# Attention kernel on one Trainium2 core: the group-norm statistics are multiplied at unit 7 of the next slot, in another PSUM bank

## The chip, the cores and the metric

The kernel runs on one core of one Trainium2 chip. The metric is the device time of one execution in microseconds (us). The engines are named as in the profile: PE (TensorE, with PEld for its weight loads), DVE (VectorE), ACT (ScalarE), POOL (GpSimd), SP (SyncE, which issues most of the DMAs).

## The reference

The input `x` is 8 images of 256 channels and 32 by 32 pixels in float32. Two layers run one after the other. Each is a group norm over 32 groups (8 channels each), a projection to queries, keys and values (8 heads of 32 channels, 1024 positions), softmax attention per head, an output projection and a residual sum:

```python
xg = x.reshape(b, GROUPS, c // GROUPS, h, w)
xn = (xg - mean) * rsqrt(var + EPS) * gamma + beta
q, k, v = split(einsum('bchw,oc->bohw', xn, w_qkv) + b_qkv)
m = softmax(einsum('bhcs,bhct->bhst', q * scale, k * scale))
a = einsum('bhst,bhct->bhcs', m, v)
x = x + einsum('bchw,oc->bohw', a, w_proj) + b_proj
```

The first layer's weights and biases are larger than the second's, and the scores of both are taken less their row maximum before the exponential.

## The kernel before, in words

A block is one image in one layer, 16 in all. A block has two slots, one for each group `g` of four heads, so there are 32 slots; slot `n` belongs to block `j = n // 2` and `g = n % 2`, so that an even slot is a block's first. A slot has 64 units. Unit `u` stands for one head, one tile of 128 keys and one half of 512 queries; four units make a tile, eight tiles make a half. Every engine runs a list of instructions written out by hand and ordered by unit, and they meet through semaphores only.

In each unit PE multiplies the transposed scores (`scores_t`, L397, into the three banks `ps_t`), then whatever dense work falls on the unit, then a score tile for the row maxima of work 40 units ahead (`scores_for_max`, L424, into the three banks `ps_m`). Every eighth unit from 3 on (3, 11, 19, ...) the weighted values of two tiles follow (L445, into the one bank `ps_v`); at unit 43 and at unit 11 of the next slot the exponentials' sums follow (L464), partly from tiles in `acc` that POOL has added up. `scores_t` of a unit waits for the exponential three units back, and `scores_for_max` for the third reduction or sum before it in its ring of banks.

Dense work (`dense_at`) is done in steps of two parts, at units 6 + 8k and 9 + 8k, in the one bank `ps_d`. In an even slot steps 0 to 3 are the output projection of the block before (L488) and steps 4 to 7 query and key projections (L473); in an odd slot steps 0 to 3 are the value projection (L481) and steps 4 to 7 query and key projections. ACT empties `ps_d` to the high part one unit after the second part (L665), DVE to the low part another unit later (L746).

ACT does the exponentials (L646), copies `ps_v` to `raw` when a half is finished (`values_out`, L654, after the exponentials of units 4 and 36), and applies the group norm to `xn` in place (L678, after units 13, 17, 25 and 29 of an even slot). DVE reduces each score tile to row maxima (L728) and does the reciprocals and the PSUM reads. POOL adds tiles of exponentials (L897), six adds per half, each behind the exponentials of its tile.

The group norm of a block that comes two blocks later goes through all engines in an odd slot: DVE's statistics (L762), POOL's mean squares after the first add of the second half (`mean_square`, L857 to L862), DVE's sum over quarters (L767) at unit 51, PE's multiplication by the group matrix (`group_stats`, L496, two passes of 128x4 into `ps_d`) at unit 52, ACT's copy to `gm` (L671) after the exponential of unit 53, and POOL's seven small instructions to scale and shift (`scale_and_shift`, L876 to L882), which stand behind its fourth add of the second half. At unit 54 PE begins step 6 of the dense work in the same bank `ps_d`; that step has to wait until ACT has copied the statistics (L534).

DMA issues are all in SP's list and none of them belongs to this chain, but for the load of the block, which comes at the start of the odd slot.

Of the kernel before, what the change touches and what calls it, by code (L numbers as in the profile page):

```python
# [41 lines left out]
NH = S // HALF  # L42
BLOCKS = LAYERS * B
SLOTS = BLOCKS * CT
# [14 lines left out]
LATER = 1  # L59
# [5 lines left out]
ROWS_AT = 7  # L65
START_QK, START_LOW = 6, 2
STATS_AT = (23, 26, 28, 33)
GN_AT = 52
NORMALISE_AT = (13, 17, 25, 29)
LOOP_FROM, LOOP_SLOTS = 1, 4  # L70
LOOPS = (SLOTS - 4) // LOOP_SLOTS
# [87 lines left out]
def attention_layers(nc, x, w_qkv, w_proj, pars, bias_v, bias_proj, group_in, out):  # L159
    nc.disable_value_cache = True  # L160
    ctx = ExitStack()
    with ctx:
# [50 lines left out]
        ps_v = bank("ps_v")  # L213
        ps_d = bank("ps_d")
# [14 lines left out]
        gm_done = sem("gm_done")  # L229
# [4 lines left out]
        qkl_done = sem("qkl_done")  # L234
# [13 lines left out]
        raw_done = sem("raw_done")  # L248
# [138 lines left out]
        def _(pe):  # L387
# [40 lines left out]
            def weighted_values(s, hf, t):  # L428

                half = NH * s.n + hf  # L430

                pe.wait_ge(exp_done, HG * (NT * half + t + 1))
                if t == 0:
                    if isinstance(half, int) and half == 0:

                        pe.wait_ge(gm_done, 2)
                    else:

                        pe.wait_ge(raw_done, half)
                    if hf == 0:  # L440

                        pe.wait_ge(v_done, 4 * s.j + 4)
                for h in range(HG):
                    c = (s.g * HG + h) * HD
                    mm = pe.matmul(ps_v[HD * h:HD * (h + 1), :], v[s.v][:, t, c:c + HD],  # L445
                                   tile_of(half, t)[:, h, :], start=(t == 0), stop=(t == NT - 1))
                mm.then_inc(pv_done, 1)
# [45 lines left out]
            def group_stats(j, bank):  # L493

                pe.wait_ge(mv_summed, j + 1)
                mm = pe.matmul(bank[:, 0:2 * CT], group[:, :], channel_mv[:, :, :], start=True, stop=True)  # L496
                mm.then_inc(gm_ready, 1)

            def dense(s, u, first, has_next, has_second):

                step, part = dense_at(u)
                if step is None:
                    return
                if step < 0:
                    if has_next and not first:
                        project_qk(1 - s.g, s.v if s.g == 0 else 1 - s.v, 3, part)
                    return
                r = step % 4
                if step < 4:
                    if s.g == 0 and not first:  # L510
                        if part == 0:
                            if r == 0:

                                pe.wait_ge(qkl_done, 4 * (s.n + 1) + 4)
                            else:

                                pe.wait_ge(proj_done, 4 * (s.j - 1) + r)

                            pe.wait_ge(norm_done, NH * s.n - 1 + r // CT)
                        project_out(r, part)  # L520
                    if s.g == 1 and has_second:
                        if part == 0:
                            if r == 0:

                                pe.wait_ge(qkl_done, 4 * (s.n + 1) + 4)
                            else:

                                pe.wait_ge(v_done, 4 * (s.j + 1) + r)
                        project_v(1 - s.v, r, part)
                elif has_second:  # L530
                    if part == 0:
                        if s.g == 1 and s.n + 3 < SLOTS and step == STATS_BEFORE:

                            pe.wait_ge(gm_done, s.j + 3)  # L534
                        elif r:

                            pe.wait_ge(qkl_done, 4 * (s.n + 2) + r)
                        elif s.g == 1:

                            pe.wait_ge(v_done, 4 * (s.j + 1) + 4)  # L540
                        else:

                            pe.wait_ge(xn_done, CT * NH * (s.j + 2))
                            if not first:

                                pe.wait_ge(proj_done, 4 * s.j)
                    project_qk(s.g, 1 - s.v, r, part)
                elif not has_next and LAST_OUT <= step < LAST_OUT + CT:
                    piece = step - LAST_OUT
                    if part == 0:  # L550

                        pe.wait_ge(proj_done, 4 * s.j + piece)
                        pe.wait_ge(norm_done, NH * s.n + 1)
                    project_out(piece, part)

            def slot(s, first=False, has_next=True, has_second=True, has_third=True):
                prev = None if first else Slot(s.n - 1, s.j - (1 - s.g), (s.phase + 3) % 4)
                for u in range(UNITS):
                    scores_t(s, u, has_third)
                    dense(s, u, first, has_next, has_second)  # L560
                    if has_next or AHEAD + u < UNITS:
                        scores_for_max(s.n, s.qk, u)

                    for half in range(max(0, NH * s.n - 1), NH * s.n + 1):
                        if summed_at(half) == (s.n, u):
                            sums(half, (*range(pooled_in(half), NT), POOLED_TILES))
                    if not has_next and u == LAST_SUMS_AT:
                        sums(HALVES - 1, (*range(POOLED_END[-1], NT - 2), POOLED_TILES), last=False)
                    if u % (PV_TILES * HG) == PV_AT:
                        for done in range(u // HG - PV_TILES, u // HG):  # L570
                            if done >= 0:
                                weighted_values(s, done // NT, done % NT)
                            elif not first:
                                weighted_values(prev, NH - 1, NT + done)
                    if s.g == 1 and has_third and u == GN_AT:

                        pe.wait_ge(qkl_done, 4 * (s.n + 2) + STATS_BEFORE - 4)
                        group_stats(s.j + 2, ps_d)
                    if not has_next and u == LAST_KT0_AT:

                        pe.wait_ge(proj_done, 4 * (BLOCKS - 1) + CT)
                        pe.wait_ge(norm_done, HALVES - 2)
                        project_out(CT, 0)
                    if not has_next and u == LAST_KT0_AT + 1:
                        max_bank_free(MAX_PLACE["sums", HALVES - 1] + 1)
                        project_out(CT + 1, 0, last_bank)
# [43 lines left out]
        def _(act):  # L630
# [50 lines left out]
            def slot(s, first=False, has_next=True, has_second=True, has_third=True):  # L681
                for u in range(UNITS):
                    exp(s, u)
                    if u == PV_AT + LATER and not first:
                        values_out(NH * s.n - 1)
                    if u == PV_AT + LATER + UNITS // NH:
                        values_out(NH * s.n)
                    if s.g == 1 and has_third and u == GN_AT + LATER:
                        group_stats_out(s.j + 2, ps_d)
                    if s.g == 0 and has_second and not first and u in NORMALISE_AT:  # L690
                        normalise(s.j + 1, 1 - s.v, NORMALISE_AT.index(u))
                    step, part = dense_at(u, LATER)
                    if part == 1 and step < 0 and has_next and not first:
                        qk_high(s.n + 1, 1 - s.g, s.v if s.g == 0 else 1 - s.v, 3)
                    if part == 1 and step >= 4 and has_second:
                        qk_high(s.n + 2, s.g, 1 - s.v, step - 4)
# [22 lines left out]
        def _(dve):  # L719
# [80 lines left out]
            def slot(s, first=False, has_next=True, has_second=True, has_third=True):  # L800
                for u in range(UNITS):
# [20 lines left out]
                            divide(half, half // NH % CT, half % NH)  # L822
                    if s.g == 1 and has_third and u in STATS_AT:
                        channel_stats(s.j + 2, s.v, STATS_AT.index(u))
                    if s.g == 1 and has_third and u == GN_AT - 1:
                        add_quarters(s.j + 2)

            for part in range(CT * NH):
# [22 lines left out]
        def _(pool):  # L851
# [45 lines left out]
                pool.tensor_tensor(acc[hf][:, :, :], a[:, :, :], tile_of(half, t)[:, :, :], ALU.add).then_inc(pool_added, 1)  # L897

            def slot(s, first=False, has_next=True, has_second=True, has_third=True):
                for hf in range(NH):  # L900
                    for t in range(1, pooled_in(NH * s.n + hf)):
                        add(NH * s.n + hf, hf, t)
                        if s.g == 1 and has_third and hf == 1 and t == 1:
                            mean_square(s.j + 2)
                        if s.g == 1 and has_third and hf == 1 and t == 4:
                            scale_and_shift(s.j + 2, s.v)

            for tile, value in ((ones, 1.0), (neg_half, -0.5), (eps, EPS)):
                pool.memset(tile[:, :], value).then_inc(constants_set, 1)
# [14 lines left out]
MV_STEPS = 4  # L924
GN_STEPS = 7
LAST_OUT = 5
LAST_SUMS_AT = 59
LAST_KT0_AT = 60
STATS_BEFORE = 6
POOLED_TILES = -1  # L930

_OUT = (B, C, 32, 32)
# [40 lines left out]
```

## Time and profile before

| what | us |
|---|---|
| median of 3 runs (2107.35 to 2112.71) | 2108.15 |
| the profiled execution, its own time | 2116.79 |
| its span | 2115.0 |
| PE busy | 2080.4 (98%) |
| POOL busy | 1781.6 (84%) |
| DVE busy | 1699.9 (80%) |
| ACT busy | 1248.6 (59%) |

Busy time of PE is a union of instructions that overlap, and their ends are modelled, so the start times of successive instructions say more than durations. PEld is the weight loads of PE, which normally run beside a multiplication. A bracket behind a row of the timeline gives the idle time of the engine just before the instruction and what ended it. The times in the timeline are from the span's start.

### The profile page before, as it was taken

What the parts mean: (1) busy time and instruction counts of PE and PEld (TensorE: products, weight loads), DVE (VectorE), ACT (ScalarE), POOL (GpSimd) and SP (SyncE); (2) the same over time, 40 slices, a digit from 0 to 9 for tenths busy, and PEclk for the clock granted to TensorE, in tenths of its full rate; (3) what the DMA queues carried; (4) which work ended last, traced back from release to release, by engine and by line L of the source; (5) the groups of instructions that cost most, each with busy time, mean ns of one, the idle gap of its engine ahead of it and who ended that gap; (6) DMA issues with size and microseconds to landing.
All of it is one profiled execution on the core that took longest, in us unless ns stands there. A gap on an engine that the chain in (4) does not pass through costs nothing.

```text
span 2115.0 us, 31151 instructions
## 1 busy us (share of the span) xinstructions
PE 2080.4 (98%) x10568; PEld 1148.4 (54%) x10568; DVE 1699.9 (80%) x2896; ACT 1248.6 (59%) x2321; POOL 1781.6 (84%) x565
## 2 busy tenths in 40 slices
PE   6999999999999999999999999999999999999998
PEld 3455555555555555555555555555555555556543
DVE  4788888888888888888888888888887888888882
ACT  1456656565565665656556566565656656566554
POOL 2598888898888988988988888988889889889885
PEclk9899999999999999999999999999999999999999
DMA  4332233422234332244422334232343322433211
GB/s 125 61 88 48 59 88 81 100 56 68 59 81 101 76 77 52 58 100 101 100 40 62 86 81 100 58 73 58 75 100 81 80 50 52 100 81 81 49 32 40
DMA packets 208525, 156.40 MB, mean 74 GB/s; under 512 B 166512, under 2 KB 166640, under 8 KB 208368
## 3 DMA queue, kind: packets, MB, share of 16 engines
q1 hardware_dynamic: 207792, 152.84, 31.9%
q10 hardware_dynamic: 576, 1.57, 0.3%
q8 instruction: 85, 1.39, 0.3%
q14 instruction: 72, 0.59, 0.1%
HBM read 36.32 MB, written 16.78 MB: 25 GB/s over the span
## 4 chain that ended last, share of the span: by engine, by line
PE 93%; DVE 3%; SPq 1%; ACT 1%; issue 1%; DMA 1%; POOL 0%; ACTq 0%; DVEq 0%; POOLq 0%
PE ps_t L397 24%; PE ps_v L445 21%; PE ps_m L424 21%; PE ps_d L473 11%; PE ps_m L464 6%; PE ps_d L488 5%; PE ps_d L481 5%; DVE raw_max L728 2%; ACT pt L646 1%; SPq L304 1%; SPq L294 1%; PE ps_m L473 0%; PE ps_m L481 0%; DMA qs<-neg_max 0%; DMA par<-pars_dram 0%
## 5 line engine op out<-in xcount | busy, mean ns | idle before, releaser
L646 ACT ACTIVATE pt<-ps_t 128x512 f32<-128x512 f32 x2048 | 1122.0, 598 | 804.0 <-PE ps_t L397 796.1
L728 DVE TENSOR_REDUCE raw_max<-ps_m 128x1 f32<-128x512 f32 x2048 | 1338.1, 686 | 301.2 <-PE ps_m L424 299.0
L897 POOL TENSOR_TENSOR acc<-acc,pt 128x2048 f32<-128x2048 f32 x315 | 1441.7, 4577 | 42.9 <-ACT pt L646 1.0
L424 PE MATMUL ps_m<-ks,qs 96*128 96x512 f32 x2048 | 990.1, 484 | 7.4 <-DVE raw_max L728 5.0
L397 PE MATMUL ps_t<-qs,ks 97*128 97x512 f32 x2048 | 843.2, 413 | 1.9 <-ACT pt L646 1.1
L397 PEld LDWEIGHTS ps_t<-qs,ks 97*128 97x128 f32 x2048 | 390.1, 191 | 371.3 <-issue 224.6
L897 POOL TENSOR_TENSOR acc<-pt 128x2048 f32<-128x2048 f32 x64 | 293.0, 4579 | 238.6 <-ACT pt L646 238.6
L445 PE MATMUL ps_v<-pt,v 128*32 128x512 f32 x4096 | 492.4, 598 | 0.0
L424 PEld LDWEIGHTS ps_m<-ks,qs 96*128 96x128 f32 x2048 | 390.5, 191 | 178.6 <-DVE raw_max L728 100.9
L473 PE MATMUL ps_d<-xn,wq 128*128 128x512 f32 x500 | 263.4, 610 | 10.0 <-ACT xn L678 5.7
L445 PEld LDWEIGHTS ps_v<-pt,v 128*32 128x32 f32 x4096 | 113.6, 109 | 259.2 <-issue 183.3
L488 PE MATMUL ps_d<-att,wp 128*128 128x512 f32 x252 | 129.1, 592 | 2.0 <-DVE att L786 2.0
L481 PE MATMUL ps_d<-wq,xn 128*128 128x256 f32 x488 | 125.2, 378 | 0.0
L473 PEld LDWEIGHTS ps_d<-xn,wq 128*128 128x128 f32 x500 | 96.2, 195 | 40.3 <-issue 10.4
L481 PEld LDWEIGHTS ps_d<-wq,xn 128*128 128x128 f32 x488 | 92.3, 189 | 17.1
L775 DVE STREAM_TRANSPOSE turned<-ps_m 128x512 f32<-128x512 f32 x64 | 45.9, 717 | 40.6 <-PE ps_m L464 38.9
L464 PE MATMUL ps_m<-pt,ones 128*32 128x512 f32 x552 | 73.8, 611 | 0.2
L464 PE MATMUL ps_m<-acc,ones 128*32 128x512 f32 x512 | 66.6, 592 | 0.0
L746 DVE SCALAR_TENSOR_TENSOR stage_ql<-ps_d,par,stage_qh 128x512 fp32r<-128x512 f32 x63 | 47.3, 751 | 13.3 <-ACT stage_qh L665 13.3
L665 ACT ACTIVATE stage_qh<-ps_d,par 128x512 fp32r<-128x512 f32 x63 | 43.0, 682 | 23.5 <-DMA ks<-stage_kh 13.7
L488 PEld LDWEIGHTS ps_d<-att,wp 128*128 128x128 f32 x252 | 47.9, 191 | 14.0 <-DVE att L786 2.7
L797 DVE SCALAR_TENSOR_TENSOR res<-ps_d,bp,res 128x512 f32<-128x512 f32 x63 | 46.8, 742 | 9.2 <-PE ps_d L488 9.2
(52 smaller groups left out, 537.5 us busy)
## 6 DMA issues: line engine op xcount, KB each, us to landing
qs<-stage_qh SPq DMA_DIRECT2D x256, 128.0 KB, 2.4
ks<-stage_kh SPq DMA_DIRECT2D x248, 128.0 KB, 2.4
qs<-stage_ql SPq DMA_DIRECT2D x128, 128.0 KB, 2.5
qs<-neg_max SPq DMA_DIRECT2D x1024, 0.5 KB, 2.0
ks<-stage_kl SPq DMA_DIRECT2D x124, 128.0 KB, 2.4
xn<-x_dram SPq DMA_DIRECT2D x16, 512.0 KB, 4.6
res<-x_dram SPq DMA_DIRECT2D x16, 512.0 KB, 4.5
between<-res SPq DMA_DIRECT2D x32, 256.0 KB, 2.3
```

The costliest lines, as they stand in the source:

```text
L397: pe.matmul(ps_t[(UNITS * s.n + u) % RING][:, :], ks[s.qk][0:KROWS + 1, h, t * P:(t + 1) * P], qs[s.qk][0:KROWS + 1, h, hf * HALF:(hf + 1) ...
L424: pe.matmul(ps_m[place % RING][:, :], qs[b][0:KROWS, h, c:c + P], ks[b][0:KROWS, h, kf * HALF:(kf + 1) * HALF], start=True, stop=True).the ...
L445: mm = pe.matmul(ps_v[HD * h:HD * (h + 1), :], v[s.v][:, t, c:c + HD], tile_of(half, t)[:, h, :], start=(t == 0), stop=(t == NT - 1))
L464: mm = pe.matmul(ps_m[place % RING][HD * h:HD * (h + 1), :], ones[:, :], tile[:, h, :], start=first and k == 0, stop=last and k == len(til ...
L473: mm = pe.matmul(bank[:, :], wq[:, kt, c:c + P], xn[parity][:, kt, hf * HALF:(hf + 1) * HALF], start=(kt == 0), stop=(kt == CT - 1))
L481: mm = pe.matmul(bank[:, t * C:(t + 1) * C], xn[parity][:, kt, (2 * r + t) * P:(2 * r + t + 1) * P], wq[:, kt, 2 * C:3 * C], start=(kt == ...
L488: mm = pe.matmul(bank[:, :], wp[:, kt, ct * P:(ct + 1) * P], att[:, kt, hf * HALF:(hf + 1) * HALF], start=(kt == 0), stop=(kt == CT - 1))
L646: act.activation(tile_of(half, t)[:, h, :], ps_t[(UNITS * s.n + u) % RING][:, :], ACT.Exp, scale=SCALE).then_inc(exp_done, 1)
L728: dve.tensor_reduce(raw_max[:, e % 2, t, kf:kf + 1], ps_m[MAX_PLACE["max", UNITS * n + w] % RING][:, :], AX.X, ALU.max)\
L746: dve.scalar_tensor_tensor(out=lo[:, cols], in0=bank[:, :], scalar=par[:, parity, 4 + 2 * which + g:5 + 2 * which + g], in1=hi[:, cols].bi ...
L797: dve.scalar_tensor_tensor(out=r, in0=bank[:, :], scalar=bp[:, ct:ct + 1], in1=r, op0=ALU.add, op1=ALU.add).then_inc(proj_done, 1)
L897: pool.tensor_tensor(acc[hf][:, :, :], a[:, :, :], tile_of(half, t)[:, :, :], ALU.add).then_inc(pool_added, 1)
```

## The change

The statistics are summed by DVE at unit 60 of the odd slot in place of 51. PE multiplies them at unit 7 of the following even slot, into `ps_v`, which lies free there between the copy of one half (after unit 4) and the next half's first weighted values (unit 11). PE waits for the copy (`raw_done`) ahead of it, and the weighted values of unit 11 get a further wait, for ACT's copy of the statistics, which stands after the exponential of unit 8. POOL's scale and shift stand ahead of all adds of the even slot. Step 6 of the odd slot waits for `ps_d` as the other steps do. The number of instructions stays what it was: 14 blocks are served in this way, before by the odd slots 1 to 27, now by the even slots 2 to 28; the first two blocks have their statistics ahead of the slots as before.

```diff
-GN_AT = 52
+GN_AT = 7
+QUARTERS_AT = 60
-STATS_BEFORE = 6
@@ weighted_values, PE
                     if hf == 0:
                         pe.wait_ge(v_done, 4 * s.j + 4)
+                        if s.g == 0 and 0 < s.n < SLOTS - 2:
+                            pe.wait_ge(gm_done, s.j + 2)
@@ dense, PE
-                        if s.g == 1 and s.n + 3 < SLOTS and step == STATS_BEFORE:
-                            pe.wait_ge(gm_done, s.j + 3)
-                        elif r:
+                        if r:
                             pe.wait_ge(qkl_done, 4 * (s.n + 2) + r)
@@ slot, PE
-                    if s.g == 1 and has_third and u == GN_AT:
-                        pe.wait_ge(qkl_done, 4 * (s.n + 2) + STATS_BEFORE - 4)
-                        group_stats(s.j + 2, ps_d)
+                    if s.g == 0 and has_second and not first and u == GN_AT:
+                        pe.wait_ge(raw_done, NH * s.n)
+                        group_stats(s.j + 1, ps_v)
@@ slot, ACT
-                    if s.g == 1 and has_third and u == GN_AT + LATER:
-                        group_stats_out(s.j + 2, ps_d)
+                    if s.g == 0 and has_second and not first and u == GN_AT + LATER:
+                        group_stats_out(s.j + 1, ps_v)
@@ slot, DVE
-                    if s.g == 1 and has_third and u == GN_AT - 1:
+                    if s.g == 1 and has_third and u == QUARTERS_AT:
                         add_quarters(s.j + 2)
@@ slot, POOL
             def slot(s, first=False, has_next=True, has_second=True, has_third=True):
+                if s.g == 0 and has_second and not first:
+                    scale_and_shift(s.j + 1, 1 - s.v)
                 for hf in range(NH):
                     for t in range(1, pooled_in(NH * s.n + hf)):
                         add(NH * s.n + hf, hf, t)
                         if s.g == 1 and has_third and hf == 1 and t == 1:
                             mean_square(s.j + 2)
-                        if s.g == 1 and has_third and hf == 1 and t == 4:
-                            scale_and_shift(s.j + 2, s.v)
```

## Rows read from the trace of the kernel before

**Rows 1.** The page: busy time, and the chain that ended last by engine.
```profile
PE 2080.4 (98%) x10568; PEld 1148.4 (54%) x10568; DVE 1699.9 (80%) x2896; ACT 1248.6 (59%) x2321; POOL 1781.6 (84%) x565
...
PE 93%; DVE 3%; SPq 1%; ACT 1%; issue 1%; DMA 1%; POOL 0%; ACTq 0%; DVEq 0%; POOLq 0%
```

**Rows 2.** Waits: engine, line, releaser; us in total, times, longest.
```profile
PEld ps_d L473 <- ACT gm L671: 10.2, 14, 0.9
...
PE ps_d L473 <- ACT gm L671: 4.2, 14, 0.4
```

**Rows 3.** Timeline of PE, odd slot: start, duration, line, tiles, [idle before].
```profile
693.36 0.40 PE L424 MATMUL ps_m<-ks,qs 96*128 96x512 f32 x1
693.60 0.28 PE L496 MATMUL ps_d<-channel_mv,group 128*128 128x4 f32 x2
693.74 0.48 PE L397 MATMUL ps_t<-qs,ks 97*128 97x512 f32 x1
...
694.29 0.39 PE L397 MATMUL ps_t<-qs,ks 97*128 97x512 f32 x1
694.97 1.13 PE L473 MATMUL ps_d<-xn,wq 128*128 128x512 f32 x2 [0.29 <-ACT gm L671]
...
702.38 0.40 PE L397 MATMUL ps_t<-qs,ks 97*128 97x512 f32 x1
702.61 1.02 PE L473 MATMUL ps_d<-xn,wq 128*128 128x512 f32 x2
```

**Rows 4.** Windows: stretch, length, busy by engine; unit 51 to 59, odd then even.
```profile
691.17:699.47 8.30, 8.01 (x39) 4.28 (x38) 6.15 (x12) 5.04 (x11) 8.07 (x4) 1.00 0.04 1
755.52:763.04 7.52, 7.52 (x38) 4.14 (x37) 5.99 (x11) 4.89 (x11) 7.23 (x3) 1.00 0.04 0
```

**Rows 5.** Timeline of ACT, the old copy, then the even slot's start.
```profile
694.75 0.17 ACT L671 ACTIVATE gm<-ps_d 128x4 f32<-128x4 f32 x1
...
709.97 0.59 ACT L654 ACTIVATE raw<-ps_v 128x512 f32<-128x512 f32 x1
710.45 2.85 ACT L646 ACTIVATE pt<-ps_t 128x512 f32<-128x512 f32 x5
...
719.68 0.81 ACT L678 ACTIVATE xn<-xn,gn_c,gn_a 128x512 f32<-128x512 f32 x1
```

**Rows 6.** Timeline of PE, even slot: around units 7 and 8, 11, and 43.
```profile
711.46 0.40 PE L424 MATMUL ps_m<-ks,qs 96*128 96x512 f32 x1
711.70 0.40 PE L397 MATMUL ps_t<-qs,ks 97*128 97x512 f32 x1
...
715.40 1.04 PE L464 MATMUL ps_m<-acc,ones 128*32 128x512 f32 x8
716.26 1.90 PE L445 MATMUL ps_v<-pt,v 128*32 128x512 f32 x16
...
747.17 1.04 PE L464 MATMUL ps_m<-acc,ones 128*32 128x512 f32 x8
748.03 1.90 PE L445 MATMUL ps_v<-pt,v 128*32 128x512 f32 x16
```

**Rows 7.** Timeline of POOL: scale and shift, then the even slot's adds.
```profile
698.98 0.20 POOL L876 TENSOR_TENSOR sq<-gm 128x2 f32<-128x2 f32 x1
...
701.42 9.32 POOL L897 TENSOR_TENSOR acc<-acc,pt 128x2048 f32<-128x2048 f32 x2
712.34 4.56 POOL L897 TENSOR_TENSOR acc<-pt 128x2048 f32<-128x2048 f32 x1 [1.60 <-ACT pt L646]
...
744.10 4.59 POOL L897 TENSOR_TENSOR acc<-pt 128x2048 f32<-128x2048 f32 x1 [3.58 <-ACT pt L646]
```

**Rows 8.** Timeline of DVE: the bank's last reader, and beside the new place.
```profile
691.78 0.75 DVE L746 SCALAR_TENSOR_TENSOR stage_ql<-ps_d,par,stage_qh 128x512 fp32r<-128x512 f32 x1 [0.15 <-ACT stage_qh L665]
...
714.30 0.74 DVE L797 SCALAR_TENSOR_TENSOR res<-ps_d,bp,res 128x512 f32<-128x512 f32 x1
```

**Rows 9.** The weight loads of the statistics' multiplication, by tile: min/median/max ns, first and last start.
```profile
L496 PEld LDWEIGHTS ps_d<-channel_mv,group x28: 190/190/192, 181.2 to 1847.0; 128*128 128x128 f32 x28
```

## The prediction

> **What bounds the kernel now.** I read the page first. PE is busy 98% of the span and carries 93% of the chain that ended last; DVE, the next on that chain, carries 3% [rows 1]. So a microsecond counts where it is one of PE's, and work elsewhere counts only if PE comes to wait for it. The wait table comes second: in the steady slots almost nothing holds PE but one wait that returns 14 times, L473 behind ACT's copy of the statistics. It is listed for the matrix (4.2 us, at most 0.4) and for the weight loads (10.2 us, at most 0.9) [rows 2]. The two overlap and are not to be added; neither is the delay itself, since a modelled end of a matmul covers part of the hole. So third come the timeline's start times, and fourth two windows of equal work.
>
> In the steady stream the next matrix instruction starts 0.23 to 0.24 us after a score product (711.46 to 711.70 [rows 6], 702.38 to 702.61 [rows 3]). At unit 54 the same step takes 694.97 - 694.29 = 0.68 us [rows 3]: 0.45 us are lost before L473 starts. The windows give the whole price. From the weighted values of unit 51 to those of unit 59 an odd slot needs 8.30 us and an even slot, with the same products but without the statistics, 7.52 us [rows 4]. The surplus is 0.78 us, and it has two parts: the statistics' own multiplication and the wait.
>
> The own part: L424 at 693.36, the pair L496, L397 at 693.74, so 0.38 us where 0.24 is normal, +0.14; then two instructions to L397 at 694.29 take 0.55 where 0.47 is normal, +0.08 [rows 3]. That is 0.22 us. The wait is the rest, 0.78 - 0.22 = 0.56 us. It splits into the 0.45 us seen before L473 and about 0.1 us of a pipeline that fills anew behind it (L473 has 1.13 us there against 1.02 at 702.61 [rows 3]).
>
> **What the change removes.** Step 6 no longer needs ACT's copy. What is late next at unit 54? The bank `ps_d` must have been read by DVE's L746, which ends at 691.78 + 0.75 = 692.53 [rows 8], 2.0 us before the start that the stream would have (694.29 + 0.23 = 694.52). DVE and ACT are busy 6.15 and 5.04 of the 8.30 us; over the 7.52 us of the even window they carry 5.99 and 4.89 [rows 4], so neither limits the pace once the stall goes: an even slot already runs that stretch with no idle PE (7.52 busy of 7.52). I take the whole 0.56 us as gained. There are 14 such places: the weight loads count 28 for two passes each, from 181.2 to 1847.0 us [rows 9]. 14 x 0.56 = 7.8 us.
>
> **What it moves on PE.** The two-pass multiplication goes from unit 52 to unit 7. In steady surroundings I charge the same 0.22 us, so the move costs nothing net. The ends for its price in the new place: below, 0 (it hides wholly beside the neighbours); above, nothing overlaps, two weight loads of 0.19 [rows 9] and the pair's 0.28 [rows 3], 0.66 us. I stay at 0.22 because both neighbours are of the same kind at both places (L424 before, L397 after). Against it the net is -0.22 to +0.44 us each, -3.1 to +6.2 us in all.
>
> **The new wait at unit 7** (`raw_done`). ACT's copy of `ps_v` runs from 709.97 to 710.56 [rows 5]. PE issues L424 of unit 7 at 711.46 and L397 of unit 8 at 711.70 [rows 6]; the multiplication stands between them. The copy is 1.1 us ahead: no wait. Behind this wait stands all of PE's list, so if the copy came later than about 711.6, each 0.1 us would cost 1.4 us in all.
>
> **The new wait at unit 11** (`gm_done`). ACT copies the statistics after the exponential of unit 8. Five exponentials (units 5 to 9) take 2.85 us from 710.45 [rows 5], 0.57 each, so the fourth is over at about 712.75. The multiplication is over by then (711.7 plus 0.3), and the 0.17 us copy ends near 712.95. PE reaches the weighted values at 716.26 plus 0.22 [rows 6]: 3.5 us to spare. Does one more wait instruction cost PE time in itself? The values of unit 11 in an even slot already have three waits (exponential, copy, values) and start 716.26 - 715.40 = 0.86 us after the sum's last pack. Those of unit 43, with only one wait, start 748.03 - 747.17 = 0.86 us after theirs [rows 6]. Two more waits cost nothing visible; I charge a third with nothing and keep 0.1 us each, 1.4 us, as its upper end. On this the Trainium skill speaks against the change: "Perfetto Trace Analysis", section "Identifying Dependency Chains", says that an instruction with several engines to wait for may get separate semaphore instructions ahead of it, and "Advanced Engine Details and Errata", section "Network/Comms", puts a sequencer's read of a semaphore at 50 to 100 ns. An estimate from that page's figures would be 14 x 0.05 to 0.1, 0.7 to 1.4 us given back, 2101 to 2102 us in place of my time; the equal 0.86 us above speak against it.
>
> **ACT and DVE.** The copy of the statistics keeps its 0.17 us [rows 5] and moves into a row of exponentials that are catching up; the exponential of unit 9 slips by that much, and PE needs it at unit 12, behind the weighted values, after 718 us. DVE's sum over quarters moves nine units later, and PE's multiplication follows a further eleven units after that. Both are covered.
>
> **POOL.** Scale and shift take 701.42 - 698.98 = 2.44 us [rows 7]. They now start near 713.0, when `gm` arrives, and end near 715.5. Two things wait for that. First the adds: the even slot's first add starts at 712.34 now and would start at 715.5, 3.1 us late. Six adds end at 744.10 - 3.58 = 740.52 now [rows 7], so at 743.7 then. The next add has to wait for ACT until 744.10 anyway: the 3.58 us of idle time take up the delay. PE's sum of unit 43 reads `acc` at 747.17 [rows 6], 3.5 us later. Second the normalisation: L678 starts at 719.68 [rows 5], 4.2 us after the new end. In the odd slot POOL gains 2.44 us that nothing waits for.
>
> **Sum.** 2116.79 - 14 x 0.56 = 2109.0 us for the profiled execution (span 2115.0, and 1.8 us around it). The median of the runs stands 8.64 us below that execution; I carry that over: 2108.15 - 7.8 = 2100.3, a gain of 0.37%.
>
> **Rivals.**
>
> *A. The statistics cost more at unit 7, or the waits have a price.* For it: at unit 52 a part of the multiplication may have hidden in the slack of a PE that was about to stall, and my 0.22 us comes from that place alone. Against it: L397 follows at once, not yet stalled. With a further 0.22 to 0.44 us the gain is 1.6 to 4.7 us: 2103.5 to 2106.5, middle 2105.
>
> *B. The stall is not lost but moves*: PE is held at unit 54, or soon behind, by a reduction of DVE's or an exponential instead, or at unit 7 by the `raw` copy. For it: DVE is busy 80% over the kernel and 5.99 of 7.52 us in the even window [rows 4]. Against it: that same window shows PE without a gap, and the copy's 1.1 us. It would give 2107 to 2109, middle 2108.
>
> *C. Slower: POOL's small instructions are held up in their new place and the adds come late.* The mechanism: seven dependent instructions, each of which may be held for one DVE instruction. With L797 beside them (0.74 us [rows 8]) that is up to 7 x 0.74 = 5.2 us more. The adds then end at 743.7 + 5.2 = 748.9, past the sum's 747.17, and PE waits 1.7 us in 14 slots, 24 us against 7.8 gained: 2124 us. It decides from 3.5 us of extra time on. Against it: in their old place, too, DVE worked beside them, and they took 2.44 us. The Trainium skill's "SBUF — State Buffer", section "Who interferes with whom", has a rule that would make such a hold-up: a DVE instruction with two SBUF inputs and a GpSimd instruction that reads SBUF exclude each other for a whole instruction. By it nothing happens here, as L797, like L746 beside the old place, takes one input from PSUM [rows 8].
>
> **How the numbers follow.** The forecast 0.70, A 0.16, B 0.08, C 0.06. By itself the forecast spans about 2098 to 2102.5 (the multiplication cheaper by up to 0.16 us, a wait priced, and scatter of the medians); 0.3% of 2108.15 is 6.3 us, about what a measurement of this kernel can tell from no change, and lies at 2101.8, only 1.5 us above my time. So of the forecast 0.62 falls into faster and 0.08 within; A gives 0.03 faster and 0.13 within; B is within (0.07) but for 0.01 slower; C is slower, but for 0.01. Faster 0.65, same 0.28 + 0.01 = 0.29, slower 0.06. The range goes from 2097.2, the free multiplication (2100.3 - 3.1), to 2107, all of A and the nearer side of B.
>
> **What would show it.** In the trace after: no L473 behind L671; the stretch from unit 51 to 59 of an odd slot at 7.52 us; the stretch from unit 3 to 11 of an even slot longer by 0.22 us; the first add of an even slot 3 us later and POOL's idle time before the second half's first add down from 3.58 to about 0.5 us; L678 with no wait for POOL. I am wrong if L496 shows idle PE ahead of it, if its neighbours are further apart than 0.5 us, or if L464, L445 or L646 comes to wait for POOL.

## The result, and the profile after

| what | before | after |
|---|---|---|
| median of 5 runs, us | 2108.34 (2107.35 to 2112.71) | 2101.26 (2096.8 to 2106.51) |
| ratio to before | 1 | 0.9952, 95% interval 0.9936 to 0.9967 |
| the profiled execution, us | 2116.79 | 2101.26 |
| its span, us | 2115.0 | 2099.5 |

The kernel is faster by half a per cent. The forecast was 2100.3 us and a gain of 7.8 us; the medians differ by 7.1 us, the ratio says 10 us (7 to 13.5).

Page of the kernel after: busy time, and the chain that ended last by engine. PE's busy time falls by 11 us while its instructions stay 10568, and the chain is now PE's to 96% [rows 1]. Most of that fall is not the change's: a second profile of the kernel before, taken later, has 2071.6 us.

```profile
PE 2069.4 (99%) x10568; PEld 1147.0 (55%) x10568; DVE 1698.7 (81%) x2896; ACT 1248.0 (59%) x2321; POOL 1782.2 (85%) x565
...
PE 96%; DVE 3%; issue 0%; ACT 0%; DMA 0%; POOL 0%; SPq 0%; DVEq 0%; ACTq 0%; POOLq 0%
```

The waits of the kernel after (engine, line, releaser; us in total, times, longest). The two lines of L473 behind ACT's `gm` [rows 2] are gone from the list (that line is now L476, and L445 and L488 are L448 and L491). POOL now waits for the copy 16 times (2 before), where it idled for ACT's exponentials; PE has no wait for ACT's `gm` or `raw`, nor for POOL.

```profile
POOL acc L897 <- ACT pt L646: 167.7, 51, 37.4
...
POOL sq L876 <- ACT gm L671: 66.3, 16, 10.8
```

PE's timeline after, at unit 54 of an odd slot (start, duration, line, tiles). L476 starts 0.23 us behind L397, where it took 0.68 us [rows 3].

```profile
694.33 0.39 PE L397 MATMUL ps_t<-qs,ks 97*128 97x512 f32 x1
694.56 1.02 PE L476 MATMUL ps_d<-xn,wq 128*128 128x512 f32 x2
```

The same view at units 7 to 9 of the following even slot. The multiplication stands between L424 and L397 with no idle time in brackets, and L424 to L397 takes 0.37 us (0.38 at its old place [rows 3]).

```profile
703.40 0.40 PE L424 MATMUL ps_m<-ks,qs 96*128 96x512 f32 x1
703.63 0.28 PE L499 MATMUL ps_v<-channel_mv,group 128*128 128x4 f32 x2
703.77 0.48 PE L397 MATMUL ps_t<-qs,ks 97*128 97x512 f32 x1
704.09 0.39 PE L424 MATMUL ps_m<-ks,qs 96*128 96x512 f32 x1
704.33 0.40 PE L397 MATMUL ps_t<-qs,ks 97*128 97x512 f32 x1
704.56 1.02 PE L491 MATMUL ps_d<-att,wp 128*128 128x512 f32 x2
```

Windows of the kernel after, units 51 to 59 of the odd slot and 3 to 11 of the even one (length, busy by engine). The first was 8.30 us long [rows 4].

```profile
691.44:698.95 7.51, 7.51 (x37) 4.14 (x37) 6.06 (x12) 4.88 (x10) 6.92 (x3) 1.00 0.06 4
698.95:708.41 9.46, 9.46 (x55) 4.90 (x58) 7.70 (x13) 5.97 (x13) 5.07 (x9) 1.00 0.43 84
```

ACT and POOL after. The `raw` copy is over at 702.51, PE's multiplication starts at 703.63, and ACT's copy of the statistics ends at 705.31, 3.1 us before the weighted values of unit 11 (708.41). POOL begins at once, its seven instructions take 2.43 us (2.44 before), and its idle time before the second half's first add has shrunk from 3.58 us [rows 7] to 0.25. This slot is the odd one of the 14, as will be seen: in the other 13 that idle time is 0.53 us.

```profile
701.92 0.59 ACT L654 ACTIVATE raw<-ps_v 128x512 f32<-128x512 f32 x1
...
705.14 0.17 ACT L671 ACTIVATE gm<-ps_v 128x4 f32<-128x4 f32 x1
```

```profile
705.39 0.19 POOL L876 TENSOR_TENSOR sq<-gm 128x2 f32<-128x2 f32 x1 [3.84 <-ACT gm L671]
...
707.82 4.57 POOL L897 TENSOR_TENSOR acc<-pt 128x2048 f32<-128x2048 f32 x1
712.53 23.47 POOL L897 TENSOR_TENSOR acc<-acc,pt 128x2048 f32<-128x2048 f32 x5
736.25 4.57 POOL L897 TENSOR_TENSOR acc<-pt 128x2048 f32<-128x2048 f32 x1 [0.25 <-ACT pt L646]
```

**Where the 15.5 us between the two spans lie.** The steady slots repeat with a period of two slots, read as the distance between starts of weighted values sixteen apart: 128.04 us before, 127.44 us after. That is 0.60 us for each of 14 places, 8.4 us. The remaining 7.1 us lie elsewhere. The first weighted values start at 79.36 us before and at 74.53 after (4.8 us); two periods of the first profile, the one at the turn of the layers and one behind it, were 128.91 and 128.20 us long (1.0 us); the end took 1.3 us less. The start and the end hold no instruction of the change, and the two longer periods hold one place each like the others, so the experiments had to say whether these stretches belong to it.

### The profile page after: what moved, and what is told of

It reads as the page before. It is cut to its first block, busy times and chain, and to the rows that moved or that the text cites. A ratio compares the mean times of both kernels' runs of the same rounds, so it can differ in the third digit from the quotient of the medians.

```text
span 2099.5 us, 31165 instructions
## 1 busy us (share of the span) xinstructions
PE 2069.4 (99%) x10568; PEld 1147.0 (55%) x10568; DVE 1698.7 (81%) x2896; ACT 1248.0 (59%) x2321; POOL 1782.2 (85%) x565
## 4 chain that ended last, share of the span: by engine, by line
PE 96%; DVE 3%; issue 0%; ACT 0%; DMA 0%; POOL 0%; SPq 0%; DVEq 0%; ACTq 0%; POOLq 0%
PE ps_t L397 25%; PE ps_m L424 22%; PE ps_v L448 22%; PE ps_d L476 10%; PE ps_m L467 6%; PE ps_d L491 5%; PE ps_d L484 5%; DVE raw_max L728 2%; PE ps_m L476 0%; PE ps_m L484 0%; DMA par<-pars_dram 0%; DVE ps_m L781 0%; ACT xn L678 0%; DVE turned L775 0%; DVE att L786 0%
## 5 line engine op out<-in xcount | busy, mean ns | idle before, releaser
L424 PE MATMUL ps_m<-ks,qs 96*128 96x512 f32 x2048 | 987.2, 483 | 8.0 <-DVE raw_max L728 5.6
L397 PE MATMUL ps_t<-qs,ks 97*128 97x512 f32 x2048 | 842.9, 413 | 1.3 <-ACT pt L646 1.1
L397 PEld LDWEIGHTS ps_t<-qs,ks 97*128 97x128 f32 x2048 | 389.6, 190 | 370.1 <-issue 222.9
L448 PE MATMUL ps_v<-pt,v 128*32 128x512 f32 x4096 | 491.1, 597 | 0.0
L424 PEld LDWEIGHTS ps_m<-ks,qs 96*128 96x128 f32 x2048 | 389.9, 190 | 177.3 <-DVE raw_max L728 101.0
L476 PE MATMUL ps_d<-xn,wq 128*128 128x512 f32 x500 | 258.5, 600 | 5.7 <-ACT xn L678 5.7
L448 PEld LDWEIGHTS ps_v<-pt,v 128*32 128x32 f32 x4096 | 113.5, 109 | 258.4 <-issue 187.2
L491 PE MATMUL ps_d<-att,wp 128*128 128x512 f32 x252 | 129.0, 592 | 2.0 <-DVE att L786 2.0
L476 PEld LDWEIGHTS ps_d<-xn,wq 128*128 128x128 f32 x500 | 96.3, 193 | 29.9 <-issue 9.3
L491 PEld LDWEIGHTS ps_d<-att,wp 128*128 128x128 f32 x252 | 47.9, 191 | 13.9 <-DVE att L786 2.7
## 6 DMA issues: line engine op xcount, KB each, us to landing
qs<-stage_qh SPq DMA_DIRECT2D x256, 128.0 KB, 2.4
ks<-stage_kh SPq DMA_DIRECT2D x248, 128.0 KB, 2.4
qs<-stage_ql SPq DMA_DIRECT2D x128, 128.0 KB, 2.4
ks<-stage_kl SPq DMA_DIRECT2D x124, 128.0 KB, 2.4
```

The costliest lines, as they stand in the source:

```text
L397: pe.matmul(ps_t[(UNITS * s.n + u) % RING][:, :], ks[s.qk][0:KROWS + 1, h, t * P:(t + 1) * P], qs[s.qk][0:KROWS + 1, h, hf * HALF:(hf + 1) ...
L424: pe.matmul(ps_m[place % RING][:, :], qs[b][0:KROWS, h, c:c + P], ks[b][0:KROWS, h, kf * HALF:(kf + 1) * HALF], start=True, stop=True).the ...
L476: mm = pe.matmul(bank[:, :], wq[:, kt, c:c + P], xn[parity][:, kt, hf * HALF:(hf + 1) * HALF], start=(kt == 0), stop=(kt == CT - 1))
L491: mm = pe.matmul(bank[:, :], wp[:, kt, ct * P:(ct + 1) * P], att[:, kt, hf * HALF:(hf + 1) * HALF], start=(kt == 0), stop=(kt == CT - 1))
```

## The experiments

All times are for runs on the same chip as their own runs of the kernel before; the period is that of the profiled execution of each.

| kernel | ratio to before, 95% interval | period, us |
|---|---|---|
| before, first profile | | 128.04 |
| before again | 1.0002 (0.9993 to 1.0012) | 127.99 |
| after, first profile | 0.9952 (0.9936 to 0.9967) | 127.44 |
| after again | 0.9960 (0.9949 to 0.9972) | 127.43 |
| early copy | 0.9966 (0.9953 to 0.9978) | 127.44 |
| POOL's part alone | 0.9995 (0.9985 to 1.0004) | 127.99 |
| wait at unit 9 | 1.0009 (0.9994 to 1.0024) | 128.07 |
| statistics at unit 6 | 0.9959 (0.9941 to 0.9977) | 127.44 |
| statistics at unit 5 | 1.0018 (1.0006 to 1.0030) | 128.28 |
| three powers more | 0.9986 (0.9975 to 0.9997) | 127.61 |
| the same, tile last | 0.9962 (0.9947 to 0.9976) | 127.44 |
| eight powers more | 1.0189 (1.0172 to 1.0207) | 130.1 to 131.8 |
| no statistics | 0.9963 (0.9945 to 0.9980) | 127.44 |
| the same, tile last | 0.9942 (0.9928 to 0.9956) | 127.22 |

### Both kernels again: what is scatter

> The kernel before, unchanged, against itself. Theory (the stall of 0.56 us at 14 places is the whole change in the steady slots): ratio 1.000, odd stretch from unit 51 to 59 8.30 us again, period of two slots 128.04 us. Open before it runs: the profile of the kernel before also lost 0.86 us at the turn of the layers and some 5 us in the start phase against the changed kernel. If these belong to the kernel, the start phase up to 70 us and the turn look here as they did in the first profile; if they are scatter between executions, they differ here from it, with the same program.

> The changed kernel again. Theory: period of two slots 127.44 us, 0.60 us less than before, 8.4 us over 14 places, so a ratio of 0.996 (gain 7.8 to 8.4 us); what stands beyond that in the first comparison (10 us by the ratio, 15.5 us in the spans of the two profiles) is scatter of the start phase. Rival (the change also speeds up the start phase or the turn of the layers): a ratio of 0.9952 or less again and the start phase shorter than in the kernel before by the same 5 us.

The kernel before ran against itself to 1.0002. Its second profile has a span of 2106.4 us, 8.6 us less than its first with the same program, and the period at the turn of the layers is 128.0 us. The 0.9 us of the first profile lie in one stretch of scores, and its wait list has a wait there that the second has not (PE's L397 for the DMA into `qs`, 0.6 us, once). The start differs most: its first multiplication of statistics in the slots starts at 174.16 us, in the first profile at 181.44. The end scatters too: the last 15 distances between starts of weighted values add up to 105.5 to 108.6 us over the 14 profiles of this text, whatever the kernel. So the start phase, the turn and the end are scatter, and the period belongs to the change. One small part of the rest does as well: the period behind the turn is 0.15 us longer in the second profile again (128.14), and in that of POOL's part alone, and in no kernel that multiplies in the even slot. The old stall is longer at this one place, 8.44 us from unit 51 to 59 where the usual place of the same profile has 8.29:

```profile
1323.68:1332.12 8.44, 8.00 (x39) 4.28 (x39) 6.15 (x12) 4.94 (x12) 8.14 (x5) 1.00 0.04 2
```

The changed kernel again gave 127.43 us and a ratio of 0.9960, 8.4 us of 2112. The rival (a start phase made faster) fell: in this pair the changed kernel had the slower start (first weighted values at 77.86 us).

Windows of the two profiles of the kernel before over the same 60 us of the start, the first profile's row first, the second's in the next fence (length, busy by engine, granted clock as a share of full speed, DMA). It is the same program; the granted clock of PE is 0.80 in the one and 0.94 in the other, means of stretches at its two levels, 1.00 (2.4 GHz) and 0.50 (1.2 GHz).

```profile
30.00:90.00 60.00, 52.97 (x153) 27.57 (x152) 44.37 (x77) 18.22 (x32) 18.30 (x5) 0.80 0.34 69
```

```profile
30.00:90.00 60.00, 52.02 (x185) 26.84 (x183) 49.60 (x87) 23.16 (x42) 24.74 (x7) 0.94 0.40 79
```

A window of the second profile for comparison with the changed kernel's 9.46 us: units 3 to 11 of an even slot.

```profile
699.50:708.72 9.22, 9.22 (x53) 4.67 (x56) 7.69 (x13) 5.85 (x11) 7.62 (x2) 1.00 0.44 87
```

### Early copy: the wait without the move

```diff
-                    if s.g == 1 and has_third and u == GN_AT + LATER:
+                    if s.g == 1 and has_third and u == GN_AT:
                         group_stats_out(s.j + 2, ps_d)
```

> The kernel before with one edit: ACT copies the statistics after the exponential of unit 52, not 53; multiplication, bank and POOL's place stay. Theory (only the wait at unit 54 counts): the exponential of unit 52 ends near 694.24 on the first profile's time axis and the copy near 694.42, before PE's 694.52, so the stall goes nearly or wholly: 0.45 to 0.56 us each, 6.3 to 7.8 us, ratio 0.9963 to 0.997. Rival (the gain comes from the move to unit 7, to the other bank or from POOL's freed list): within 0.1% of the kernel before, as the multiplication and POOL's work stand where they stood.

The period is 127.44 us, the changed kernel's own. From unit 51 to 59 of an odd slot it takes 7.74 us: the 7.52 us of a stretch without the multiplication, and the 0.22 us of the multiplication itself, with nothing left for a wait. A window of that stretch and the timelines of PE and ACT (of another slot) follow: the multiplication is where it was (unit 52, `ps_d`), the copy ends at 690.71, and L473 starts at 690.92, 0.23 us behind L397.

```profile
559.66:567.40 7.74, 7.74 (x40) 4.34 (x39) 6.16 (x12) 5.01 (x12) 7.60 (x2) 1.00 0.04 0
...
690.00 0.28 PE L496 MATMUL ps_d<-channel_mv,group 128*128 128x4 f32 x2
...
690.69 0.39 PE L397 MATMUL ps_t<-qs,ks 97*128 97x512 f32 x1
690.92 1.02 PE L473 MATMUL ps_d<-xn,wq 128*128 128x512 f32 x2
...
690.54 0.17 ACT L671 ACTIVATE gm<-ps_d 128x4 f32<-128x4 f32 x1
```

The ratio, 0.9966, is not to be told from 0.9960. One unit in ACT's order is worth as much as the whole change; unit 7, the other bank and POOL's freed odd slot add nothing to it. The cover is thin, though: 0.2 us between copy and user, against 3.1 us in the changed kernel, and the wait list still has L473 behind `gm` once, with 0.4 us. That is the place behind the turn, where the stretch took 7.97 us; the changed kernel takes 7.51 us there.

### POOL's part alone

```diff
             def slot(s, ...):                      # POOL
+                if s.g == 0 and has_second and not first:
+                    scale_and_shift(s.j + 1, 1 - s.v)
...
-                        if s.g == 1 and has_third and hf == 1 and t == 4:
-                            scale_and_shift(s.j + 2, s.v)
```

> The kernel before with only POOL's part of the change: scale and shift stand ahead of the adds of the even slot. Theory: no change, ratio 1.000 (within 0.1%); POOL's first add of an even slot moves by 1 to 2.5 us and PE's wait for the copy of the statistics is still there 14 times. Rival (POOL's uninterrupted adds in the odd slot are worth something): at least 2 of the 8 us of gain, ratio 0.999 or less.

The period is 127.99 us as in the second profile of the kernel before, and the wait list has both lines of [rows 2] with the same totals. POOL's part is worth nothing. The first add of an even slot was to move by 1 to 2.5 us and did not: it starts 5.38 us behind unit 3's weighted values, 5.32 to 5.34 in the kernel before, as scale and shift are done before the exponentials that it waits for.

### The wait put back, two units behind the new place

```diff
+                        if step == 0 and part == 1 and has_second:
+                            pe.wait_ge(gm_done, s.j + 2)
                         project_out(r, part)
```

> The changed kernel with one wait more: PE's dense work of unit 9 in an even slot waits for ACT's copy of the statistics, two units behind their multiplication, as unit 54 did in the kernel before. Theory (the gain is the cover between multiplication and first user, not the place): PE would reach unit 9's L491 at 704.56 on the changed kernel's time axis and the copy ends at 705.31, so a hole of 0.8 us and some 0.1 us of refilling, 14 times: 12.6 us more than the changed kernel, ratio to the kernel before about 1.002. Rival (unit 7 and the free bank are what pays): the wait costs nothing much, ratio 0.996 to 0.997.

The gain is gone: 128.07 us, 1.0009. The kernel has the move, the bank and POOL's order, and is no faster than before. The wait costs less than I wrote, 0.63 us a period and not 0.9. PE's timeline of this kernel, a usual slot:

```profile
325.98 0.39 PE L397 MATMUL ps_t<-qs,ks 97*128 97x512 f32 x1
326.74 1.13 PE L491 MATMUL ps_d<-att,wp 128*128 128x512 f32 x2 [0.37 <-ACT gm L673]
```

From L397 to L491 it is 0.76 us instead of 0.23, 0.53 lost, and 0.10 for the refill. My 0.75 us of hole came from the slot at 703 us of the changed kernel, which is not a usual one: ACT's copy ends 1.68 us after the multiplication's start there, and 1.40 or 1.41 us after it at the 13 others. A figure for 14 places should be read at more than one of them.

### The multiplication at units 6 and 5: how near the bank's copy is

The edit is `GN_AT = 6` and `GN_AT = 5` in the changed kernel; ACT's copy of the statistics moves along.

> The changed kernel with the multiplication one unit earlier, at unit 6, behind a dense step. Theory: ACT's copy of the bank ends at 702.51 on the changed kernel's time axis and the multiplication would be issued near 702.9, so there is no wait yet; 0.1 to 0.2 us of its own cost, ratio 0.995 to 0.996, no measurable difference to unit 7. Rival (the copy's margin is smaller than I read it): a hole before it, 0.3 us or more 14 times, ratio 0.9975 or more.

> The changed kernel with the multiplication at unit 5. Theory: it would be issued at 701.85 on the changed kernel's time axis, and ACT's copy of the bank ends only at 702.51: a hole of 0.7 us and 0.1 us of refilling, 14 times, 11 us more than the changed kernel, ratio about 1.0015. Rival (a wait for raw is harmless as the queue of PE covers it): ratio 0.996 as at unit 7.

Unit 6 is as good as unit 7, to 0.01 us in the period. At unit 5 the price is 0.84 us a period (0.8 expected). PE's timeline and PE's wait line there:

```profile
702.05 0.39 PE L424 MATMUL ps_m<-ks,qs 96*128 96x512 f32 x1
703.01 0.39 PE L499 MATMUL ps_v<-channel_mv,group 128*128 128x4 f32 x2 [0.56 <-ACT raw L654]
...
PE ps_v L499 <- ACT raw L654: 7.9, 14, 0.6
```

The bracket shows 0.56 us and the period 0.84: idle time of a matrix engine whose ends are modelled tells less than the distance of starts.

### POOL made later

```diff
                     scale_and_shift(s.j + 1, 1 - s.v)
+                    for k in range(3):             # 8 in the other run
+                        pool.tensor_tensor(spare[:, :], var[:, :], neg_half[:, :], ALU.pow).then_inc(spare_step, 1)
+                        pool.wait_ge(spare_step, 3 * (s.j - 1) + k + 1)
...
```

> The changed kernel with three more powers of 128x2 (0.79 us each, 2.4 us) behind POOL's scale and shift, ahead of the even slot's adds; their result goes nowhere. Theory: in the changed kernel the six adds of the even slot's first half end at 736.0 us of its time axis and PE's sum reads them at about 739.3, so 3.3 us are to spare: no change, ratio 0.996, and POOL starts the second half about 2 us later without anybody's waiting. Rival (POOL's order is already near PE's path): 1 us or more per slot, ratio over 1.001.

> The same with eight more powers, 6.3 us. Theory: the adds end 3.0 us after PE would read them, and PE's sum of unit 43 waits for POOL in 14 even slots: 42 us more than the changed kernel, ratio about 1.016. Rival (PE has more slack there, or makes the hole good later): under 20 us more, ratio under 1.006.

With eight powers PE's sum waits for POOL in each of the 14 even slots, and the mean period is 130.54 us, 3.10 us more than the changed kernel's (3.0 expected). That it comes so near is in part luck. Most periods are 130.1 us, 2.66 us more: the eight powers took 6.15 us, POOL had 3.6 us to spare at 13 places and 3.3 at the one that I had read, and 0.17 us belong to something else (below). Three periods are 131.7 to 131.8 us, and what lengthens them is open. Waits and PE's timeline of that kernel:

```profile
PE ps_m L469 <- POOL acc L899: 32.8, 14, 2.6
```

```profile
754.24 1.06 PE L469 MATMUL ps_m<-pt,ones 128*32 128x512 f32 x8
757.86 1.06 PE L469 MATMUL ps_m<-acc,ones 128*32 128x512 f32 x8 [2.55 <-POOL acc L899]
```

So POOL's late start does end on PE's path, but only past the 3.3 to 3.6 us that are to spare. With three powers the trace names no wait of PE for POOL, and yet the period was 0.17 us too long, in places where POOL plays no part. The edit had done something else too: the new tile `spare` was allocated ahead of the tiles of queries, keys and values, and moved them by its 8 bytes (the eight powers' run has it too).

> The changed kernel with three more powers on POOL as in the run before, but the tile that takes their result is allocated behind all others, so that every other tile lies where it lies in the changed kernel. In the run before, the period of two slots was 127.60 us against 127.44 us with no wait of PE for POOL in the trace, and single stretches between weighted values took 7.56 to 7.57 us against 7.52. Theory (the 0.16 us come from the moved tiles, POOL's margin holds): period 127.44 us, ratio 0.996. Rival (POOL's 2.4 us do cost PE 0.16 us per period by a way the trace does not name): period 127.60 us again, ratio 0.9975 or more.

With the tile last the period is 127.44 us and the ratio 0.9962. The three powers, 2.3 us on POOL, cost nothing, and the rival there fell. The wait list of this kernel puts 57.9 us of ACT's idle time down to POOL, which the changed kernel's puts to PE's scores; as the period stayed, it delayed nobody.

### The multiplication left out

```diff
                         pe.wait_ge(raw_done, NH * s.n)
-                        group_stats(s.j + 1, ps_v)
...
```

ACT's copy stays in its place, fills `gm` from a constant and no longer waits for PE. Both new waits of PE stay.

> The changed kernel without PE's multiplication of the statistics in the slots; ACT fills gm from a constant in its place, so the normalisation of 14 blocks uses wrong statistics. Theory: the multiplication itself costs 0.20 us at unit 7, so 2.8 us over 14 places: period of two slots 127.24 us and ratio 0.9947. Rival (at unit 7 it costs what its two weight loads and passes take one after the other, 0.66 us): 9 us less than the changed kernel, ratio 0.992. If it were hidden altogether: no difference to the changed kernel, 0.996.

> The changed kernel without PE's multiplication of the statistics in the slots, as in the run before (ACT fills gm from a constant, so the normalisation of 14 blocks uses wrong statistics), but with the constant's tile allocated behind all others. In the run before, the stretch from unit 3 to 11 of an even slot took 9.30 us instead of 9.46, but several others took 7.56 instead of 7.52, and the ratio was 0.9963. Theory (the multiplication costs 0.20 us, the rest came from the moved tiles): the stretch at 9.26 us, all others as in the changed kernel, period 127.24 us, ratio 0.9947. Rival (leaving it out gains nothing): period 127.4 us or more, ratio 0.996.

With its constant's tile (16 bytes) among the others the kernel gained nothing over the changed one; with the tile last the period is 127.22 us, 0.22 us less, the price that the prediction had read at unit 52. The stretch from unit 3 to 11 of an even slot is 9.23 us there. It has both new waits and no multiplication, and the kernel before, with neither, takes the same in its second profile (9.22 to 9.23 us): the waits themselves cost nothing that can be seen.

```profile
575.99:585.22 9.23, 9.23 (x53) 4.68 (x56) 7.70 (x13) 5.95 (x13) 5.00 (x9) 1.00 0.44 88
```

The difference between the two, 0.22 us a period for the same instructions, is the tiles' position.

## Why the prediction came true, point by point

- **The bound and the stall.** 0.56 us at each of 14 places was the forecast. Against the second profile of the kernel before the period fell by 0.55 us, against the first by 0.60. The wait put back takes it all away, the copy one unit earlier gives it all without any move: the mechanism is shown from both sides.
- **What is late next.** Nothing: L476 follows at 0.23 us, and the stretch takes 7.51 us, forecast 7.52. Rival B, a stall that moves, fell.
- **The move on PE.** Forecast 0.22 us in the new place; the stretch from unit 3 to 11 went from 9.22 us in the second profile (9.26 in the first) to 9.46 us, and leaving the multiplication out gives 0.22. Rival A fell.
- **The wait for `raw`** had 1.1 us of cover by the forecast, and none is seen at unit 7 nor at unit 6; at unit 5 it costs 0.84 us.
- **The wait at unit 11.** No wait. That a further wait instruction costs PE nothing was right, but the reading for it was not: the values of unit 43 have two waits in the code (exponential and copy), not one, so the equal 0.86 us speak of one wait more and not of two. What shows it is the equal stretch with and without the new waits, so the 0.7 to 1.4 us estimated from the Trainium skill's "Advanced Engine Details and Errata", section "Network/Comms", did not come. The copy's end was a step that missed: I had it 1.25 us behind the multiplication's start, and it came 1.41 us behind in usual slots and 1.68 in the one shown. I took the exponentials 5 to 9 as unbroken, but the multiplication delays the score of unit 8, and ACT idles before that exponential. The cover was 3.4 us in usual slots and 3.1 in the one shown, not 3.5, and nothing hung on it.
- **POOL.** In the slot shown the adds started 3.5 us later (8.87 us behind unit 3's weighted values instead of 5.34) and 0.25 us of idle time were left; in the 13 usual ones 3.25 us later, with 0.53 us left. The forecast was 3.1 and 0.5. Rival C fell by its own condition: the seven small instructions take 2.42 to 2.43 us in their new place, with a DVE instruction of L797 beside them (706.46 to 707.20), so nothing holds them up. The point from which C decides, 3.5 us by the forecast and 3.3 to 3.6 by the profile after, lies between the two kernels with 2.3 and 6.15 us more.
- **The sum.** For the profiled execution I wrote 2109.0 us and it took 2101.26. The step that failed is the one that carried the start phase over unchanged: 4.8 of the 7.7 us lie before 80 us, and the kernel before shows by itself that this part moves by more than 7 us. The median, 2101.26 against 2100.3, is nearer than such a scatter entitles one to: that is luck.

## What to carry to other kernels

A copy that frees a bank should not stand directly ahead of the bank's next user. Before moving a stage elsewhere, try its copy one place earlier in the copying engine's order: here it was worth as much as the larger change. And compare stretches of equal work: the period repeated to 0.05 us between two traces of the same kernel here, while whole runs differed by 5 us.

## What the runs showed of the hardware

The times of one program stand in groups, not around a mean: run again, the kernel before took 2107.3 to 2108.2 us in three of 12 runs, with a mean granted clock of 0.997, and 2112.2 to 2113.8 us in the other nine, with 0.993 or 0.994. In the profiles the difference lies in the start phase and goes with the granted clock there. The 14 profiles of this text fall into four groups by that clock, whatever the kernel:

| granted clock, 30 to 90 us | profiles | first weighted values start at, us |
|---|---|---|
| 0.80 | 6 | 79.1 to 79.6 |
| 0.83 | 5 | 77.7 to 77.9 |
| 0.89 | 1 | 74.5 |
| 0.94 | 2 | 71.6 and 72.1 |

Why the clock is granted differently is not shown. The first profile of the kernel before has it at 0.73 in the 5 us from 40 us on, its first fall in this stretch, with PE busy for 3.73 us of them; the second has PE busy for 3.77 us of the same 5 us and keeps 1.00 until 60 us.

A tile of 8 or 16 bytes allocated ahead of others made every period 0.17 or 0.22 us longer (two pairs of kernels that differ in nothing else, ratios 0.9986 and 0.9962, 0.9963 and 0.9942). Some stretches of plain scores and dense work took 7.56 us in place of 7.52, others stayed at 7.51. Which operand's address does it is open. An experiment that adds a tile should add it last, or it measures this too.
